# Moving VectorE's hidden tiles among the scans, and signalling gate and up products apart

## What was changed

In VectorE's list `h_tile(0)` moves behind `dBx_chunk(3)`, and `h_tile(1)` behind the y3 product and the scan (2, 1). The semaphore `gu_ps`, which rose after the up product, becomes two: `gate_ps` rises after the gate product and `up_ps` after the up product; ScalarE's SiLU waits for the first, and the readers of the up product wait for the second. TensorE's gate product of tile 1 waits for `zs_ok` alone, and its up product for `xc_ok`.

```diff
             def gate_up(k, t):
-                act.wait_ge(S["gu_ps"], tiles_before(k.i - 2) + (t - k.body[0] + 1))
+                act.wait_ge(S["gate_ps"], tiles_before(k.i - 2) + (t - k.body[0] + 1))
                 g, u = gu_banks[(t - k.body[0]) % 2]
                 nc.scalar.activation(sg[:, t, :], g[:, 0:FI], ACT.Silu).then_inc(S["g_evac"], 1)
                 if not k.full:
+                    act.wait_ge(S["up_ps"], tiles_before(k.i - 2) + (t - k.body[0] + 1))
                     nc.scalar.copy(up[:, t - k.body[0], :], u[:, 0:FI]).then_inc(S["u_evac"], 1)
...
                 dve.wait_ge(S["g_evac"], tiles_before(k.i - 2) + (q + 1))
+                dve.wait_ge(S["up_ps"], tiles_before(k.i - 2) + (q + 1))
                 nc.vector.tensor_tensor(h[:, t, :], sg[:, t, :], gu_banks[q % 2][1][:, 0:FI], ALU.mult).then_inc(S["u_evac"], 1)
...
                 scan_state(k, 2, 0)
+                dBx_chunk(k, 3)
                 h_tile(k, 0)
-                dBx_chunk(k, 3)
-                h_tile(k, 1)
                 if k.tail:
...
                 scan_state(k, 2, 1)
+                h_tile(k, 1)
 
                 scan_state(k, 3, 0)
                 h_tile(k, 2)
...
-            def gate_up(j, first, t):
+            def gate_up(j, first, t, prep=0):
...
-                nc.tensor.matmul(g[:, 0:FI], lhsT, wguT[:, 0, :], start=True, stop=True)
-                nc.tensor.matmul(u[:, 0:FI], lhsT, wguT[:, 1, :], start=True, stop=True).then_inc(S["gu_ps"], 1)
+                if q == 1 and prep:
+                    pe.wait_ge(S["zs_ok"], prep)
+                nc.tensor.matmul(g[:, 0:FI], lhsT, wguT[:, 0, :], start=True, stop=True).then_inc(S["gate_ps"], 1)
+                if q == 1 and prep:
+                    pe.wait_ge(S["xc_ok"], prep)
+                nc.tensor.matmul(u[:, 0:FI], lhsT, wguT[:, 1, :], start=True, stop=True).then_inc(S["up_ps"], 1)
...
-                    if k.prep:
-                        pe.wait_ge(S["zs_ok"], pr)
-                        pe.wait_ge(S["xc_ok"], pr)
-                    else:
+                    if not k.prep:
                         wait_past(pe, "f_res", feeds(i - 4))
                     for t in range(a + 1, b):
-                        gate_up(i - 2, a, t)
+                        gate_up(i - 2, a, t, pr if k.prep else 0)
```

More of the change, by code:

```diff
@@ L164, in macaron_mamba_kernel @@
         f_bn f_stats f_var f_rstd f_neg f_shift f_norm x_amax x_scd x_inv x_sc x_norm x_mag x_t x_round x_quant
-        x_trans x_evac gu_ps g_evac u_evac h_ready h_amax h_scd h_inv h_sc h_norm h_mag h_t h_round h_quant
+        x_trans x_evac gate_ps up_ps g_evac u_evac h_ready h_amax h_scd h_inv h_sc h_norm h_mag h_t h_round h_quant
         h_trans h_evac down_ps f_res
```

## What the kernel has to compute

```python
def fp4_linear(x, w):                      # blocks of 16, scale = max|x| / 6, rounded to the FP4 grid
    return jnp.einsum('bsk,nk->bsn', fp4_quant_dequant(x), fp4_quant_dequant(w))
def ffn(x):                                # w_gate, w_up (352, 128), w_down (128, 352)
    h = silu(fp4_linear(x, w_gate)) * fp4_linear(x, w_up)
    return fp4_linear(h, w_down)
def attn(x):
    xi, z = jnp.split(x @ in_proj_w.T, 2, axis=-1)          # 256 channels each
    xc = silu(conv4(xi) + conv_b)
    xp = xc @ x_proj_w.T                                    # dt_raw (1), B (16), C (16)
    dt = softplus(dt_raw @ dt_proj_w.T + dt_proj_b)
    # 16 states per channel: h = exp(dt*A) * h + (dt*xc) * B ; y = sum_n h * C
    return ((y + xc * D) * silu(z)) @ out_proj_w.T
x = x + 0.5 * ffn(layernorm(x))
x = x + attn(layernorm(x))
x = x + 0.5 * ffn(layernorm(x))
```

## The kernel as it stood

| | |
|---|---|
| time, median of 3 runs | 774.78 us (772.04 to 775.85) |
| profiled execution: time, span | 773.9 us, 772.1 us |
| busy, share of the span | DVE 88%, PE 76%, POOL 69%, ACT 68% |
| scans, VectorE (L746) | 192 of mean 1206 ns, 64 of mean 1260 ns |
| dBx, VectorE (L726) | 128 of mean 1196 ns |
| gate product into f_ps, TensorE (L926) | 34.2 us busy, 48.3 us idle before it, 47.8 until ACT xc L532 |
| sg from f_ps, ScalarE (L500) | 14.9 us busy, 46.7 us idle before it, all until PE a_ps L927 |

### Profiler output for the unedited kernel

One profiled execution on the slowest core, in us unless ns is written; L12 is line 12 of the kernel. 1 busy time (PEld: TensorE's weight loads), 2 busy tenths in 40 slices (PEclk: granted clock), 3 DMA queues, 4 the chain that ended last, 5 costly groups with the idle time before them and its releaser, 6 DMA issues. The chain is left out here.

```text
span 772.1 us, 9673 instructions
## 1 busy us (share of the span) xinstructions
PE 585.5 (76%) x3095; PEld 450.7 (58%) x3095; DVE 677.3 (88%) x1013; ACT 522.6 (68%) x1167; POOL 534.7 (69%) x382
## 2 busy tenths in 40 slices
PE   2667676878777879698878789687988788866675
PEld 1345555565555657576666567475766676646444
DVE  7536999999899989999998999899999999999742
ACT  3647868776757677767767677668677686774453
POOL 4333878687667868868686778778687887868432
PEclk9799999889988979898999979898999999988786
DMA  3006143333221513332332514233333234330000
GB/s 85 1 7 210 55 166 135 105 112 116 80 104 57 172 60 113 120 112 100 107 96 79 156 54 152 83 112 115 101 105 120 74 110 149 118 133 1 7 14 14
DMA packets 30063, 73.58 MB, mean 95 GB/s; under 512 B 3291, under 2 KB 13628, under 8 KB 30012
## 3 DMA queue, kind: packets, MB, share of 16 engines
q1 hardware_dynamic: 29024, 72.53, 28.5%
q10 hardware_dynamic: 988, 0.43, 0.2%
HBM read 70.33 MB, written 2.62 MB: 94 GB/s over the span
## 5 line engine op out<-in xcount | busy, mean ns | idle before, releaser
L378 POOL TENSOR_TENSOR hC<-hs,BC 128x1024 f32<-128x1024 f32 x128 | 346.4, 2710 | 85.4 <-DVE hs L746 85.1
L746 DVE TENSOR_TENSOR_SCAN hs<-dA_ps,dBx 128x512 f32<-128x512 f32 x192 | 229.0, 1206 | 0.7
L473 ACT ACTIVATE dA_ps<-dt,negA 128x255 f32<-128x255 f32 x384 | 166.5, 471 | 64.4 <-DVE hs L746 64.2
L726 DVE TENSOR_TENSOR dBx<-BC,dtx_ps 128x1024 f32<-128x1024 f32 x128 | 153.1, 1196 | 0.0
L912 PE MATMUL y_ps<-ident,hC 128*128 128x128 f32 x1024 | 140.2, 286 | 13.9 <-POOL hC L378 13.8
L912 PEld LDWEIGHTS y_ps<-ident,hC 128*128 128x128 f32 x1024 | 125.4, 149 | 27.5 <-POOL hC L378 17.1
L746 DVE TENSOR_TENSOR_SCAN hs<-dA_sb,dBx 128x512 f32<-128x512 f32 x64 | 79.4, 1260 | 0.0
L370 POOL TENSOR_TENSOR h_xn<-h_q,h_sc 128x704 f32<-128x704 f32 (+1 forms) x22 | 42.6, 1934 | 48.8 <-DVE h_q L651 48.8
L926 PE MATMUL f_ps<-wguT,xqT 128*128 128x352 f32 x64 | 34.2, 626 | 48.3 <-ACT xc L532 47.8
L1050 PE MATMUL f_ps<-wdT,hqT 128*128 128x128 f32 (+1 forms) x384 | 60.3, 297 | 13.7 <-ACT hqT L509 13.7
L972 PE MATMUL a_ps<-nT,inT 128*128 128x256 f32 x256 | 65.6, 414 | 0.0
(11 more groups left out here) (152 smaller groups left out, 1213.8 us busy)
## 6 DMA issues: line engine op xcount, KB each, us to landing
BC<-bc_rows SPq DMA_DIRECT2D x64, 1024.0 KB, 5.6
fx<-in_L_attn_x_dram SPq DMA_DIRECT2D x16, 128.0 KB, 2.1
out_dram<-yo SPq DMA_DIRECT2D x16, 128.0 KB, 1.9
bc_rows<-bc SPq DMA_DIRECT2D x16, 32.0 KB, 1.5
in_raw<-in_L_attn_in_proj_w_dram ACTq DMA_DIRECT2D x1, 256.0 KB
sg<-in_L_ffn_w_down_dram SPq DMA_DIRECT2D x1, 176.0 KB, 3.8
sg<-in_L_ffn_w_gate_dram SPq DMA_DIRECT2D x1, 128.0 KB, 3.5
sg<-in_L_ffn_w_up_dram SPq DMA_DIRECT2D x1, 128.0 KB, 4.0
```

The lines of the kernel that those rows point to most:

```text
L378: nc.gpsimd.tensor_tensor(hC[b][:], hs[b][:], C.unsqueeze(2).to_broadcast([P, CN, NH, L]), ALU.mult).then_inc(S["hC_ok"], 1)
L473: last = nc.scalar.activation(dst[:, hh, 1:L], dt[p][:, hh, 1:L], ACT.Exp, scale=negA[:, hh, s:s + 1])
L726: nc.vector.tensor_tensor(dBx[c % 2][:], BC[g][:, 0, at:at + CN, :].unsqueeze(2).to_broadcast([P, CN, NH, L]), dtx_ps[:].unsqueeze(1).to_b ...
L746: nc.vector.tensor_tensor_scan(hs[s][:, j].rearrange(flat), dA.rearrange(flat), dBx[c % 2][:, j].rearrange(flat), 0.0, ALU.mult, ALU.add). ...
```

## Timing with the edit

Run time went down by 0.71%.

The change takes 768.52 us (median of 6 runs, 767.41 to 769.47) against 774.42 us before: ratio 0.9929, 95% interval 0.991 to 0.9949. 5.9 us are gained, where 12.8 were forecast.

A forecast was written before the change was run, and what follows sets the result against it. The prediction took VectorE to set the pace where the change acts. From 774.8 us it took 18.9 us of h-tile waits for sg and added back 6 us of f_bn waits for ScalarE: about 762 us, range 757 to 770 us.

The forecast's parts named there:

- VectorE sets the pace, and its waits for sg are what can be had, 18.9 us: VectorE, h tiles in ten full iterations: 20 waits for sg, 1.9 us an iteration, all expected to go, 18.9 us at most.
- The first wait is covered by a dBx of 1.2 us, the second by more work in front and by an earlier sg: Waits before tiles 0 and 1 (1.08, 1.32 us): dBx fills one; 0.7 us more cover and earlier sg remove the other.
- The change adds no work; a scan counts 1.2 us wherever it stands: VectorE's list: no work added; the scan now between tile 0 and tile 1 was counted at 1.2 us.
- 6 us come back where the feed statistics f_bn wait for ScalarE's copy: VectorE's f_bn waiting for ScalarE's copy fx: 0.6 us comes back in each of ten iterations, 6 us.
- 762 us: Forecast time of the whole kernel: 774.8 - 18.9 + 6, about 762 us.
- its two terms: The forecast sum's 18.9 us of removed h-tile waits for sg and 6 us of returning f_bn waits for ScalarE's copy.
- In iterations with two tiles the earlier gate signal gives at most a few tenths: Two-tile iterations, where VectorE's order does not change: the earlier gate signal gains at most a few tenths.
- The way to end slower: tile 1's banks come free late, and ScalarE's work behind them slips: Tile 3's products and ScalarE's table load slip, delaying chunk 4's exponentials: 0.4 us an iteration, 779 us; slower had chance 0.03.

The follow-up runs named there:

- run 12: Not a label but a verb and 12 us: the signals alone, VectorE's old order with split signals and tile 1's gate product waiting for z alone, 762.20 us.
- the old kernel with a gap put in: Kernel before, old signals and waits, with h tile 2 moved between scans (2, 1) and (3, 0) in the ten full iterations: 790.49 us, ratio 1.0215.

## Looking back

### Why the prediction was only half right

The main cause of the measured outcome: the change consists of a part that gains and a part that takes half of it back. Run alone, the split signals with the earlier second gate product gave 762.2 us, 12.0 us under the kernel before. Run alone, the new order of VectorE gave 775.3 us, nothing. Together they gave 768.5 us, because h tile 1 (the product of the second token tile, moved in between two scans) lets GpSimd's multiplication start first, and the second scan, with both inputs in SBUF, stands until that is done: 3.18 us instead of 1.2, ten times, 20 us of the engine that sets the pace. With the multiplication held back by one added wait the scan took 1.22 us and the kernel 761.8 us. With h tile 1 put ahead of both scans, and everything else as in the change, the kernel took 758.2 us. So the place of this one tile costs 10.3 us, and the rest of the new order, which covers the wait before tile 0, is worth 4.0 (758.2 against 762.2).

- *VectorE sets the pace, and its waits for sg are what can be had, 18.9 us.* Right. All of these waits of the h tiles for SiLU's result `sg` are gone in the changed kernel, and VectorE's idle time fell by 22.8 us.
- *The first wait is covered by a dBx of 1.2 us, the second by more work in front and by an earlier sg.* Right: sg of tile 1 waited 0.55 us for its product instead of 2.51, and neither h tile waited.
- *The change adds no work; a scan counts 1.2 us wherever it stands.* This is the step that failed. The duration was that of a scan which follows another without a gap. The group of scans that read both inputs from SBUF rose from 79.4 to 99.9 us. What I had to see stood in the trace before: GpSimd's multiplication took 3.20 us beside those two scans, against 2.35 to 2.38 where it began beside a scan with an input in PSUM. And six scans with both inputs in SBUF, outside the full iterations, already took 1.60 to 2.20 us, each begun inside that multiplication. The two engines hold each other up there, and the order of issue decides which one pays. When GpSimd does, it costs little: it had 85 us of idle time before these instructions, and the fastest kernel, 758.2 us, is one in which it pays. The Trainium skill, SBUF — State Buffer, section "Who interferes with whom", puts it as "Issue order, not op shape, decides who blocks." By that sentence too the traces agree: 3.20 and 2.33 us (two scans) with the scan first, 2.35 and 3.18 us (one scan) with GpSimd first.
- *6 us come back where the feed statistics f_bn wait for ScalarE's copy.* Not in the changed kernel: these waits fell from 5.3 to 2.5 us over the span, since the stretched scan held VectorE back by as much. They did come where the scan was not stretched: with GpSimd held back, 10.2 us in the ten full iterations, against 2.2 before. So the mechanism was real, and its size was 8.0 us there (6.1 over the whole span) against the 6 forecast.
- *762 us.* The sum comes out for the change without the stretched scan: 761.8 us with GpSimd held back, and its two terms are there in the first of them: no h tile waits for `sg`, and the waits for the copy grow by 6.1 us. The forecast left out 20 us of scan time. About half of that was hidden, since a VectorE that is held up by the scan no longer waits for the copy (0.3 us in the full iterations instead of 10.2), and the two kernels differ by 6.8 us. That the measured 768.5 us still lies in the stated range, 757 to 770, is luck: nothing in the forecast allowed for the stretched scan.
- *In iterations with two tiles the earlier gate signal gives at most a few tenths.* Probably too low, though there is only one profile of each kernel. Before the first and behind the last tile-0 product the changed kernel is 1.8 us shorter than before, and the other three kernels with the split signals 2.0 to 4.7, while the two without them are not shorter. The cause was not followed up.
- *The way to end slower: tile 1's banks come free late, and ScalarE's work behind them slips.* A trace of it is there. ScalarE's waits before its copy of the B and C rows (`bc`) rose from 0.8 to 8.5 us in the full iterations. But the signals alone show 7.2 us there and run 12 us faster than before, so it is not what took the gain.

How far this reaches: the order of issue was changed by experiment for one pair, the scan (3, 0) and GpSimd's multiplication of chunk 2. That the place of the inputs matters rests on what the traces hold anyway: in the kernel before, 108 scans with dA in PSUM begin while such a multiplication runs, and all take 1.21 to 1.23 us. The scan (3, 0) itself with its `dA` in PSUM was not tried.

### What to carry to other kernels

When an instruction with two SBUF inputs on VectorE runs near a GpSimd instruction, look at both durations and ask which began first: the one that began second stands for nearly all that is left of the first, and a reorder that leaves a gap of 0.4 us can hand that bill from the idle engine to the one that sets the pace. Keep such instructions side by side, or let GpSimd wait for the last of them: an added wait on GpSimd was worth 6.8 us here. Look for single long instructions in a group whose mean is a little high; six of 64 lifted it from about 1.21 to 1.26 us here. And time the parts of a change alone: one part of this one gained twice what the whole did.

### What the runs showed of the hardware

- A scan held up by GpSimd is shown as busy, not as idle: VectorE's busy share went from 88% to 91% while the engine did the same work. No row of waits names the cause; only the durations do. They are 1.2 us when free, and otherwise the rest of GpSimd's instruction plus 1.08 us, in the changed kernel, in the new order alone and in the old kernel with a gap put in (3.18, 2.35, 3.19 us).
- A scan of the same size with one input in PSUM is not held up: 1.21 to 1.23 us in all 108 cases in the kernel before in which it began beside GpSimd's multiplication.
- The reverse takes the same form: hC issued behind the scans' start ended 2.17 us after them, in the kernel before and in that with h tile 1 first (412.88 and 410.71).
